# Dequantization products moved from VectorE to GpSimd in the prologue of a transformer block

**Trace summary.** One profiled execution on the slowest core, in us unless ns is written; L12 is line 12 of the kernel. 1 busy time (PEld: TensorE's weight loads), 2 busy tenths in 40 slices (PEclk: granted clock), 3 DMA queues, 4 the chain that ended last, 5 costly groups with the idle time before them and its releaser, 6 DMA issues.

```text
span 1254.5 us, 22903 instructions
## 1 busy us (share of the span) xinstructions
PE 1160.1 (92%) x8396; PEld 852.3 (68%) x8396; DVE 861.7 (69%) x2251; ACT 759.1 (61%) x1550; POOL 482.9 (38%) x457
## 2 busy tenths in 40 slices
PE   5787799899999999999998999989999999999997
PEld 4676577667776776677776776767766666666666
DVE  8964876687858767585866767587676676576623
ACT  4656266566665556566665655656666555566772
POOL 0244443433443244534443343534434233433343
PEclk9998999999999999999999999999999999999999
DMA  5116011314221033412312033411422043202001
GB/s 149 47 55 173 2 52 59 88 59 127 84 87 38 30 122 115 111 60 87 101 52 68 35 105 116 116 29 61 134 85 61 10 130 115 76 10 65 22 27 51
DMA packets 70319, 94.48 MB, mean 75 GB/s; under 512 B 9920, under 2 KB 56384, under 8 KB 70208
## 3 DMA queue, kind: packets, MB, share of 16 engines
q1 hardware_dynamic: 62544, 86.53, 22.7%
q10 hardware_dynamic: 7664, 6.49, 1.7%
HBM read 48.57 MB, written 44.04 MB: 74 GB/s over the span
## 4 chain that ended last, share of the span: by engine, by line
PE 65%; DVE 18%; DMA 8%; issue 3%; ACT 3%; POOL 2%; SPq 1%; POOLq 0%; DVEq 0%; ACTq 0%
PE bank L913 20%; PE bank L1076 10%; PE bank L1037 10%; PE bank L986 10%; PE bank L1022 8%; DVE MX L826 4%; DVE bank L828 4%; PE bank L968 3%; DMA QF<-in_L_attn_encodings 3%; DMA QS<-qk_parts 3%; PE bank L1009 2%; DVE A L879 2%; PE bank L978 2%; DMA PR<-in_L_ffn_gate_W_packed 1%; POOL A L600 1%
## 5 line engine op out<-in xcount | busy, mean ns | idle before, releaser
L670 ACT ACTIVATE PR<-bank 128x512 f32<-128x512 f32 (+3 forms) x768 | 369.7, 492 | 348.3 <-PE bank L1022 345.0
L600 POOL TENSOR_TENSOR A<-A,U 128x512 f32<-128x512 f32 x128 | 167.9, 1312 | 413.1 <-DVE A L879 413.1
L828 DVE CUSTOM_DVE_ANT_0 bank<-bank,causal 128x128 f32<-128x128 f32 (+3 forms) x512 | 249.1, 493 | 82.6 <-PE bank L986 80.2
L986 PE MATMUL bank<-KS,QS 96*128 96x512 bf16 (+3 forms) x768 | 239.6, 335 | 41.8 <-DVE MX L828 20.1
L1076 PE MATMUL bank<-WD,HI 128*128 128x256 f32 x1024 | 253.7, 314 | 12.5 <-POOL LO L605 12.1
L1022 PE MATMUL bank<-QS,KS 99*128 99x512 bf16 (+3 forms) x768 | 254.7, 338 | 5.4 <-DMA QS<-MT 3.9
L913 PE MATMUL bank<-xT,WG 128*128 128x256 f32 x1536 | 249.1, 301 | 1.7 <-DVE xT L787 1.7
L913 PE MATMUL bank<-xT,WU 128*128 128x256 f32 x1536 | 248.4, 300 | 0.4 <-ACT WU L626 0.4
L913 PEld LDWEIGHTS bank<-xT,WG 128*128 128x128 f32 x1536 | 209.9, 192 | 26.3 <-issue 14.0
L913 PEld LDWEIGHTS bank<-xT,WU 128*128 128x128 f32 x1536 | 208.0, 191 | 19.7 <-issue 9.8
L826 DVE TENSOR_REDUCE MX<-bank 128x1 f32<-128x512 f32 x256 | 175.8, 687 | 63.6 <-PE bank L986 62.4
(11 more groups left out here) (105 smaller groups left out, 1172.8 us busy)
## 6 DMA issues: line engine op xcount, KB each, us to landing
KS<-qk_parts SPq DMA_DIRECT2D x32, 384.0 KB, 5.9
QS<-qk_parts SPq DMA_DIRECT2D x32, 384.0 KB, 6.8
qk_parts<-PX SPq DMA_DIRECT2D x28, 384.0 KB, 2.6
head_outputs<-OD SPq DMA_DIRECT2D x32, 256.0 KB, 2.0
qk_parts<-PX SPq DMA_DIRECT2D x28, 256.0 KB, 3.0
xn_parts<-PX SPq DMA_DIRECT2D x12, 512.0 KB, 3.8
xT<-xn_parts ACTq DMA_DIRECT2D x12, 512.0 KB, 3.8
res<-in_L_attn_encodings SPq DMA_DIRECT2D x20, 256.0 KB, 3.1
```

What stands on the lines that cost most here:

```text
L600: nc.gpsimd.tensor_tensor(A[:, i % 2, :], A[:, i % 2, :], U[:], ALU.mult).then_inc(product, 1)
L670: nc.scalar.activation(PR[:, t % 2, h, 0:512 - off], wbank[use % 2][:, 0:512 - off], ACT.Exp, scale=0.25).then_inc(w_free, 1)
L828: nc.vector.tensor_tensor_reduce(out=bank[:, 0:w], in0=bank[:, 0:w], in1=causal[:, 512 - w:], scale=1.0, scalar=LOWEST, op0=ALU.add, op1=A ...
L986: last = nc.tensor.matmul(dst[:, 0:k1 - k0], QS[0:KS_ROWS, g % 2, h, qb * P:(qb + 1) * P], KS[0:KS_ROWS, g % 2, h, k0:k1], start=True, sto ...
```

**Timings so far.**

- time, median of 3: 1257.92 us (1256.27 to 1261.27)
- profiled execution: 1256.27 us, span 1254.5 us
- PE busy: 1160.1 us (92%)
- DVE (VectorE) busy: 861.7 us (69%)
- ACT (ScalarE) busy: 759.1 us (61%)
- POOL (GpSimd) busy: 482.9 us (38%)
- mean granted TensorE clock: 0.986
- in 0 to 20 us: PE, DVE, ACT, POOL busy: 7.54, 15.57, 5.84, 1.73 us
- in 20 to 40 us: 17.07, 17.89, 14.23, 2.59 us
- in 40 to 60 us: 13.19, 19.28, 11.21, 7.03 us
- in 60 to 80 us: 14.38, 13.38, 12.69, 7.53 us

**Computes.**

```python
vals = NVFP4_LUT[idx]                       # idx: low and high nibble of each byte
vals = vals.reshape(N, K // 32, 32) * scales[:, :, None]

xn = layernorm(x)
attn = causal_attention(xn @ w_attn + b_attn) @ w_proj + b_proj       # 16 heads of 16
gate, up = xn @ Wg.T, xn @ Wu.T             # 256 -> 2048
ffn = (gelu_tanh(gate) * up) @ Wd.T         # 2048 -> 256
out = x + attn + ffn
```

**Modification.** The 12 products are no longer steps of VectorE. GpSimd does them within the step "codes", with the same operation, operands and semaphores. "codes" k stands elsewhere in the list: chunk 2 is prepared ahead of the loop, chunk 3 at the end of iteration 1, the others ahead of the norm steps and pieces of iteration k - 2 (they were behind the norm steps). The norm of the first token unit moves from iteration 0 to 1, its transposition from 1 to 2, and the FFN pieces start one iteration later, with 33 issued by the end as before.

```diff
-PIECES_UNPACK = (0, 0, 2, 5, 8, 12, 15, 18, 22, 25, 29, 33)
+PIECES_UNPACK = (0, 0, 0, 3, 7, 11, 14, 18, 22, 25, 29, 33)
...
-    steps += [("ln_load", 0, 0), ("codes", 0), ("product", 0), ("codes", 1), ("product", 1),
-              *(("ln_load", 0, u) for u in range(1, NU))]
+    steps += [("ln_load", 0, 0), ("codes", 0), ("codes", 1), *(("ln_load", 0, u) for u in range(1, NU)), ("codes", 2)]
     roots = [("ln_root", 0, 1, r) for r in range(ROOT_STEPS)]
-    between = {0: norm_steps(0, 0), 4: [("ln_moments", 0, 1)], 5: [("ln_moments", 0, 2)], 6: [("ln_moments", 0, 3)],
+    between = {1: norm_steps(0, 0), 4: [("ln_moments", 0, 1)], 5: [("ln_moments", 0, 2)], 6: [("ln_moments", 0, 3)],
...
+        if 3 <= k + 1 < NC - 1:
+            steps.append(("codes", k + 2))
         steps += between.get(k, [])
-        if k == 1:
-            steps.append(("ln_turn", 0, 0))
-        if k + 2 < NC:
-            steps.append(("codes", k + 2))
...
         steps += [("unpack", 2 * k + 1), ("unpack_rest", 2 * k)]
-        if k + 2 < NC:
-            steps.append(("product", k + 2))
-        if k == 7:
+        if k == 1:
+            steps.append(("codes", 3))
+        elif k == 2:
+            steps.append(("ln_turn", 0, 0))
+        elif k == 7:
...
             for s in STEPS:
-                if s[0] == "qk_third":
+                if s[0] == "codes":
+                    k = s[1]
+                    c = UNPACK[k]
+                    pool.wait_ge(sc_loaded[c // 4], 16)
+                    pool.wait_ge(codes_ready, k + 1)
+                    wait(pool, wt_full, 2 * k - 2)
+                    which, first = (c // 4, (c % 4) * 32) if c < 8 else (2, ((c - 8) // 2) * 64 + (c % 2) * 32)
+                    scale = SC[:, which, first:first + 32].unsqueeze(2).to_broadcast([P, 32, BLK])
+                    nc.gpsimd.tensor_tensor(WF[:, k % 2, :].rearrange("p (b w) -> p b w", w=BLK),
+                                            CODE[:, k % 2, :].bitcast(fp8).rearrange("p (b w) -> p b w", w=BLK),
+                                            scale, ALU.mult).then_inc(wf_ready, 1)
...
-                elif s[0] == "product":
-                    k = s[1]
...
-                    nc.vector.tensor_tensor(WF[:, k % 2, :].rearrange("p (b w) -> p b w", w=BLK),
-                                            CODE[:, k % 2, :].bitcast(fp8).rearrange("p (b w) -> p b w", w=BLK),
-                                            scale, ALU.mult).then_inc(wf_ready, 1)
```

More of the change, by code:

```diff
@@ L576, in _ @@
             for s in STEPS:
-                if s[0] == "qk_third":
+                if s[0] == "codes":
[9 more added lines that the diff above has]
+                                            scale, ALU.mult).then_inc(wf_ready, 1)
+                elif s[0] == "qk_third":
                     b, n = s[1:]
@@ L716, in _ @@
                     dve.wait_ge(dve_step, linked[0])
-                    wait(dve, wf_ready, k - 1)
+                    if k >= 2:
+                        dve.wait_ge(wf_ready, k - 1)
                     nc.vector.tensor_scalar(SIGN[:, k % 2, :], BOTH[:, k % 2, :], 4, 0x8080,
```

**After the run.** The edit cost 0.72% of the run time.

| | before | after |
|---|---|---|
| time, median of 7 | 1257.92 us (1253.14 to 1261.27) | 1266.78 us (1264.62 to 1270.03) |
| ratio to before | | 1.0072 (95% interval 1.0046 to 1.0098) |
| profiled execution, span | 1256.27, 1254.5 us | 1264.0, 1262.2 us |
| first q/k matmul starts at | 80.5 us | 89.5 us |
| first scores matmul starts at | 112.8 us | 121.9 us |

The change made the kernel slower by 0.7%, 8.9 us by the medians. The first q/k product starts 9.0 us later, and the 12 later groups of transposed tokens, of batch 1 to 3, are still 8.4 to 9.3 us late (the first starts at 256.0 us instead of 247.6, the last at 887.3 instead of 878.0): the loss is made before the first q/k product and then carried to the end.

A forecast was written before the change was run, and what follows sets the result against it. VectorE was taken to set the pace of the first 70 us, with TensorE nearly full behind. Swapping products cost +17 us, overlap returned some 5, sum +12: 1270 us, 1255 to 1286 in 8 of 10 cases.

The forecast's parts named there:

- VectorE sets the pace of the prologue: First 70 us: VectorE runs its steps back to back, its only notable waits 3.3 us for packed weights and 3.5 us for one turn.
- GpSimd and VectorE take turns: Prologue: GpSimd's products don't run beside VectorE's products, code steps and small steps; a first code step takes 1.31 instead of 0.42 us.
- 2.6 us for a product on GpSimd: Each of the 12 moved products, 1024 columns, estimated from 1.28 us for 512 columns; some 31 us in all.
- the swap: Per chunk, 1.22 us on VectorE is exchanged for 2.6 us on GpSimd: 12 x 1.4 = +17 us.
- 5 us of overlap: Prologue: moment steps, reads of PSUM and VectorE's waits can overlap GpSimd's products, which returns some 5 us.
- The order counted as nothing: Prologue: the later norm and the regrouped pieces were taken to cost nothing.
- The sum: Whole kernel: +17 us for exchanging products, less some 5 us of overlap, gives +12 us.
- The strongest way to the other side: Prologue: GpSimd's products overlap most u16 code steps, VectorE loses up to 14.6 us, ending near 1248 us; faster given 0.15.
- Where GpSimd's queue puts the product: Rival from a follow-up: GpSimd's multiplies and subtractions wait behind products; queued later, time falls 3 us or more; no chance given.

**Why the prediction had the direction right, and its terms too large or missing.**

**The main cause.** The products on GpSimd run in turns with VectorE's instructions. The change took 14.6 us of products from VectorE, and the stalls inside VectorE's other instructions grew by 15.6 us in the first 80 us (6.7 to 22.3 us), so that nothing of the relief was left. When the products were replaced by fills of about the same length, which read nothing, at the same place and with the same waits, 8.4 us of the stalls and 8.3 us of the time went (1266.78 to 1258.47 us; 7.7 us by the ratios to the kernel before). When 12 multiplies of 1.9 us whose results nobody reads were added to the kernel before, it took 17.4 us more, of which up to 3.9 us may be longer waits for work that stood behind them in GpSimd's queue. So this mechanism is shown, and it is large enough for the loss. A smaller part is the order: with the new order and the products still on VectorE the kernel took 0.26% more (interval 0.04 to 0.49%), some 3.3 of the 8.9 us.

**What stays open.** A balance of 15.6 - 14.6 = +1.0 us doesn't by itself make the kernel 8.9 us slower. Ahead of the first q/k product VectorE is busy only 2.6 us more than before; it is idle 6.4 us more, in waits for ScalarE's activations (0.8 to 6.2 us) and for turned tokens (3.5 to 5.8 us). With the products on GpSimd in the old order it was busy 2.5 us and idle 1.8 us more, with the new order and the products on VectorE 1.1 and 2.4 us. That a product lasts 1.91 us instead of 1.22 and so reaches TensorE later may be part of these waits; it was not measured by itself.

**VectorE sets the pace of the prologue: true, but not one for one in both directions.** With the products cut to 32 columns VectorE had 12.4 us less to do and the first q/k product came 8.2 us earlier (the kernel took 7.4 us less); other waits took the rest. With the fills 8.4 us of stalls went and it came 5.5 us earlier. With 18.7 us of stalls added, it came 20.4 us later. So a us taken away was worth some 0.65 us there, and a us added 1.1. At these rates, which is an estimate, 14.6 us of relief are worth 9.5 us and 15.6 us of stalls cost 10 to 17 us. The 4.3 us by which that product came later with the products on GpSimd in the old order lie in between. The range is wide, and that rates from separate changes hold together in one kernel is not shown.

**GpSimd and VectorE take turns: right.** It was read before the change from four rows, among them a small VectorE step of 0.89 us that ended with GpSimd's multiply. After the change a step on 6 columns took 1.90 us beside a product. That the two-input u16 code steps take turns as well, which the prediction took for granted, is shown too: 2.28 us for one beside a product, 0.69 us inside a fill.

**2.6 us for a product on GpSimd, scaled from 1.28 us for 512 columns: the step that was mis-sized.** It took 1.91 us, 1.95 in the mean of the 12. With the mean the swap is 12 x (1.95 - 1.22) = 8.8 us and not 17. An fp8 input with a broadcast scale, or the identity read twice (1.90 us for 1024 columns), isn't the f32 multiply of two tiles with double the columns.

**5 us of overlap: too low.** Of the 23.4 us of products, 15.6 us came back as stalls, so 7.8 us were hidden beside moment steps, reads of PSUM and waits. With both sizes put right, the prediction's own sum is 8.8 - 7.8 = +1.0 us, not +12.

**The order counted as nothing: missed.** With the later norm, the later turn and the first pieces one iteration later, and the products still on VectorE, the kernel took 0.26% more; in the changed kernel TensorE's single wait for the first turned tokens grew from 1.7 to 5.3 us.

**The sum.** +12 us was forecast and +8.9 us came. That they are so near is luck in good part: with its own sizes put right the sum gives +1.0 us, and what it left out, the order and VectorE's longer waits, made up for the swap that was too large. The strongest way to the other side, that GpSimd's products overlap most code steps and the kernel ends near 1248 us, failed at its condition: the code steps wait. Only with products cut down and no work of theirs on GpSimd did the time come near, 1251.08 us.

**Where GpSimd's queue puts the product** was a rival for the loss behind the prediction. With the product queued behind the activation's steps the kernel took 1265.32 us (ratio 1.0058, interval 1.0035 to 1.0081) against 1.0072: no difference that these intervals tell apart. The first q/k product came 2.2 us earlier in the trace.

**What to carry to other kernels.**

Before a step is moved from VectorE to GpSimd, look in the trace at what VectorE will run beside it. Where that is two-input or tensor_scalar work in SBUF, the account is GpSimd's duration against VectorE's (here 1.91 against 1.22 us), less what falls beside VectorE's waits, moment steps and reads of PSUM; free GpSimd time is not the measure. Even where that account is near zero, as here (+1.0 us), the kernel can lose. VectorE's busy share won't tell of it, since a stalled instruction counts as busy: compare the durations of one form in both traces, or add idle GpSimd work to the kernel before, which prices the stalls without building the change.

**What the runs showed of the hardware that was not expected.**

- A GpSimd fill, which reads nothing, lets a two-input VectorE step run at 0.69 us, but holds a tensor_scalar on u16 up (1.12 us instead of 0.29). So the two kinds of step don't wait for the same thing. The Trainium skill, page "SBUF — State Buffer", section "Who interferes with whom", puts the second input down to the shared read interface and a two-port mode to the whole pair. The first row agrees; the second agrees if the tensor_scalar ran in such a mode, which the trace doesn't tell.
- GpSimd's multiply of 1024 columns took 1.91 us with an fp8 and a broadcast f32 input, while 512 columns of two f32 tiles took 1.28 us. Columns alone don't give its time.
- A small VectorE instruction waits as well as a large one: one on 2 columns waited 0.9 us and one on 6 columns 1.7 us for the product to end.
